# One activation table set for logarithm and exponential, and the head variance's scale and epsilon inside the logarithm

## The chip, the core and the metric

The kernel runs on one core of a Trainium2 chip. The metric is the device time of one execution in microseconds (us). The core has five engines with a queue of instructions each: TensorE (PE in the profile; its weight loads are PEld), VectorE (DVE), ScalarE (ACT), GpSimd (POOL) and SyncE (SP, which here only issues DMAs). Engines meet at semaphores: an instruction adds to one when it is done, another engine waits until a count is reached.

## The reference

The input is 64 images of 96 x 96 and 64 texts of 128 tokens x 192. Each image becomes 36 patch tokens of 192 (one matrix product), the texts' tokens come behind them, so that each of the 64 samples is a sequence of 164 tokens of width 192.

```python
h = concatenate([tok(x, W), txt], axis=1)                 # 64 x 164 x 192
h = h + attn(layernorm(h), ...)                           # attention A
h = h + ffn(layernorm(h), ...)                            # attention L/S, then an MLP with gelu
```

Attention A has 12 heads of 16 and normalises queries and keys per head:

```python
qkv = layernorm(x) @ W_qkv + b_qkv
q, k = layernorm(q, qn_g, qn_b), layernorm(k, kn_g, kn_b) # over the 16 numbers of a head
out = softmax(q @ k.T * 16**-0.5) @ v @ W_proj + b_proj
```

where `layernorm` divides by `sqrt(v + 1e-5)`, `v` being the mean of the squared, centred numbers. The second attention has no such normalisation of heads. It is run in two forms: samples 0 to 31 ("large", L) with all heads, samples 32 to 63 ("small", S) with three masked branches.

## The kernel before

A **unit** is one attention of a pair of samples. There are 32 pairs, and so 64 units: units 0 to 31 are of kind A (attention A), 32 to 47 of kind L, 48 to 63 of kind S. One loop runs over the units (`run_steps`); a second loop then does the MLP of the 32 pairs. In a unit the 2 x 164 rows stand as three chunks: the two texts (128 rows each), and both images' patches in one (100 rows used).

The loop is a software pipeline written out by hand: in `step(n, ...)` of each engine stand parts of unit n - 1 (`ko`: its output), of unit n (`kb`: scores, softmax, product with v), of unit n + 1 (`kf`: its q, k, v and their preparation) and of unit n + 2 (`kp`: loading and normalising its input). Each engine carries out its own `step` strictly in the order written; nothing is planned at run time.

What the change touches is the norm of the heads of an A unit, which is prepared one step ahead (as n + 1). Its chain:

1. TensorE multiplies q and k (L1147), ScalarE copies them out of PSUM (L561) and squares them (L580). The mean was taken out of the weights during set-up, so the squares' mean is the variance.
2. VectorE sums the squares over each head into `hvar`, 128 x 72 (`head_variance`, L894), and in a second instruction multiplies by 1/16 and adds epsilon in place (L897). At the same time GpSimd multiplies q and k by the gains (`gain`, L454), as soon as the squares are there.
3. ScalarE computes `hrstd` = exp(-0.5 ln(hvar)) in two activations (`head_power`, L587 and L589). No table set was chosen by hand. The automatic one puts a table load ahead of each of the two.
4. VectorE refines it by one Newton step in three small instructions, which read `hvar` too (`head_norm`, L905, L908, L910), then multiplies q and k by it (L915) and adds the shifts (L918).
5. ScalarE writes the high half of k (L601) and of q (L610) in 16 bits, VectorE the low halves (L924, L930), and TensorE transposes them for the next step.

What stands around it in `step`, in each engine's order:

- TensorE: the score tiles for the maximum (12 tiles, L1257, in pairs), and between them the output transposes of unit n - 1 (L1326, L1156) and the q, k products of unit n + 1; then the projection of unit n - 1 (L1147), the transposes of the shifted q (L1166, L1169, `shift`), the v products, the score tiles for the exponential (L1257 again), the products with v (L1295, L1313). A score tile uses one of two banks, so tile t waits until VectorE has taken the maximum of tile t - 2.
- VectorE: the maxima of tiles 0 to 7 (L950), `head_variance`, the maxima of tiles 8 to 11, the cast and the remainder of the maximum (L958, L960), the additions of unit n - 1 (L982), a copy of the transposed q (L938), `head_norm`, the statistics of unit n + 2 (L848), k's low half, the normalisation (L879), q's low half, four copies.
- ScalarE: the copies of q and k, the square, the copies of the transposed output (L553), `head_power`, a copy of the transposed q (L616), then the exponentials of the 12 tiles (L626) with the copy of v (L572), k's and q's high halves between them.
- GpSimd: low halves of the output of unit n - 1 (L460, L462), `gain` (L454), `residual` (L445, which waits for the additions of unit n - 1), `clear_shift` (L471), the power for unit n + 2 (L429).

The semaphores of the chain are `s_hvar` (sum done), `s_hve` (scale and epsilon done), `s_hln` (logarithm done), `s_hrstd` (exponential done), `s_newton`.

Of the kernel before, what the change touches and what calls it, by code (L numbers as in the profile page):

```python
# [7 lines left out]
ALU = mybir.AluOpType  # L8
ACT = mybir.ActivationFunctionType
# [9 lines left out]
HD = D // H  # L19
PK = 256  # L20
HID = 4 * D
EPS = 1e-5
# [7 lines left out]
P = 128  # L30
# [21 lines left out]
def at(n, per, k):  # L52


    if isinstance(n, int):
        return n * per + k
    j, off = n
    return j * (2 * per) + (off * per + k)
# [7 lines left out]
def build(nc, a):  # L66
    ctx = ExitStack()
    with ctx:
        def sb(name, shape, dt=F32):
            return ctx.enter_context(nc.sbuf_tensor(name, shape, dt))  # L70

        def sem(name):
            return ctx.enter_context(nc.semaphore(name))
# [52 lines left out]
        shifts = sb("shifts", [P, 2, D])  # L126
        gw = vectors[:, VEC_GW:VEC_GW + 3]
        zeros = sb("zeros", [P, 1])
        carrier = sb("carrier", [P, 1])


# [13 lines left out]
        hvar = sb("hvar", [P, 72])  # L145
        hrstd = sb("hrstd", [P, 72])
# [53 lines left out]
        s_sq, s_hvar, s_hve, s_hrstd = sem("qk_squared"), sem("head_var"), sem("head_var_eps"), sem("head_rstd")  # L200
        s_hln, s_newton = sem("head_log"), sem("head_rstd_refined")
# [29 lines left out]
        def kind(n):  # L231
            if not 0 <= n < UNITS:
                return None
            return "A" if n < PAIRS else "L" if n < PAIRS + LARGE else "S"

        def run_steps(eng, step):

            n = -2
            while n <= UNITS:
                kinds = [kind(n + i) for i in (-1, 0, 1, 2)]  # L240
                end = n
                while [kind(end + i) for i in (-1, 0, 1, 2)] == kinds:
                    end += 1
                pairs = (end - n) // 2
                if n < 2 or n % 2 or pairs < 2:
                    step(n, n % 2, *kinds)
                    n += 1
                else:
                    with eng.Fori(n // 2, n // 2 + pairs) as j:
                        for u in range(2):  # L250
                            step((j, u), u, *kinds)
                    n += 2 * pairs
# [146 lines left out]
        def _(pool):  # L399
# [6 lines left out]
            nc.gpsimd.memset(ones[:, :], 1.0).then_inc(s_cst, 1)  # L406
            nc.gpsimd.memset(neghalf[:, :], -0.5).then_inc(s_cst, 1)
            nc.gpsimd.memset(zeros[:, :], 0.0)

            for t in hin:  # L410
                nc.gpsimd.memset(t[:, 2, :], 0.0)
# [115 lines left out]
        def _(act):  # L527
# [54 lines left out]
            def head_power(n, k):  # L582

                if k != "A":
                    return
                act.wait_ge(s_hve, at(n, 1, 1))
                nc.scalar.activation(hrstd[:, :], hvar[:, :], ACT.Ln).then_inc(s_hln, 1)  # L587
                act.wait_ge(s_hln, at(n, 1, 1))
                nc.scalar.activation(hrstd[:, :], hrstd[:, :], ACT.Exp, scale=-0.5).then_inc(s_hrstd, 1)  # L589

# [57 lines left out]
            def step(n, u, ko, kb, kf, kp):  # L648
# [14 lines left out]
                if kf:  # L663
                    head_power(nx, kf)
# [29 lines left out]
                    rows_copy(n2, xt, s_xtpe, s_xt, 1)  # L694

            act.wait_ge(s_zero, 1)
            run_steps(act, step)

            def mfront(m, u):
# [29 lines left out]
        def _(dve):  # L729
# [12 lines left out]
            V = nc.vector  # L742
# [146 lines left out]
            def head_variance(n, k):  # L889

                if k != "A":
                    return
                dve.wait_ge(s_sq, at(n, 1, 1))
                V.tensor_reduce(out=hvar[:, :], in_=sq[:, :, :, :].rearrange("p a c (h d) -> p (a c h) d", h=H),  # L894
                                op=ALU.add, axis=AX_X).then_inc(s_hvar, 1)
                dve.wait_ge(s_hvar, at(n, 1, 1))
                V.tensor_scalar(hvar[:, :], hvar[:, :], 1.0 / HD, EPS, ALU.mult, ALU.add).then_inc(s_hve, 1)  # L897

            def head_norm(n, k):
                if k != "A":  # L900
                    return
                heads = qk[:, :, :, :].rearrange("p a c (h d) -> p (a c h) d", h=H)

                dve.wait_ge(s_hrstd, at(n, 1, 1))
                V.scalar_tensor_tensor(out=newton[:, :], in0=hrstd[:, :], scalar=-0.5, in1=hrstd[:, :],  # L905
                                       op0=ALU.mult, op1=ALU.mult).then_inc(s_newton, 1)
                dve.wait_ge(s_newton, at(n, 3, 1))
                V.tensor_tensor(newton[:, :], newton[:, :], hvar[:, :], ALU.mult).then_inc(s_newton, 1)  # L908
                dve.wait_ge(s_newton, at(n, 3, 2))
                V.scalar_tensor_tensor(out=hrstd[:, :], in0=newton[:, :], scalar=1.5, in1=hrstd[:, :],  # L910
                                       op0=ALU.add, op1=ALU.mult).then_inc(s_newton, 1)
                dve.wait_ge(s_newton, at(n, 3, 3))

                dve.wait_ge(s_qkg, at(n, 1, 1))
                V.tensor_tensor(heads, heads, hrstd[:, :].unsqueeze(2).to_broadcast([P, 72, HD]),  # L915
                                ALU.mult).then_inc(s_qkn, 1)
                dve.wait_ge(s_qkn, at(n, 1, 1))
                V.tensor_tensor(qk[:, :, :, :], qk[:, :, :, :],  # L918
                                shifts[:, :, :].unsqueeze(2).to_broadcast([P, 2, C, D]),
                                ALU.add).then_inc(s_qkb, 1)  # L920
# [64 lines left out]
            def step(n, u, ko, kb, kf, kp):  # L985
# [15 lines left out]
                if kf:  # L1001
                    head_variance(nx, kf)
# [8 lines left out]
                if kf:  # L1011
                    head_norm(nx, kf)
# [533 lines left out]
```

## Time and profile before

| | us |
|---|---|
| median of 3 runs | 2600.1 |
| lowest, highest of them | 2564.15, 2608.27 |
| the profiled execution | 2593.84 |
| its span | 2591.8 |
| TensorE busy | 2265.6 (87%) |
| VectorE busy | 1892.5 (73%) |
| ScalarE busy | 1379.5 (53%) |
| GpSimd busy | 794.7 (31%) |

The span runs from the first to the last instruction of the profiled execution. Busy is the time in which an engine has an instruction running; a TensorE instruction counts from when it is let in, so that its busy share is no measure of its speed. Set-up fills about the first 90 us, the units the time to about 2015 us, the MLP the rest. TensorE's granted clock is given in shares of 2.4 GHz: 1.00 is 2.4 GHz, 0.50 is 1.2 GHz, and a number between them a stretch with both.

### The profile page before, as it was taken

What the parts mean: (1) busy time and instruction counts of PE and PEld (TensorE: products, weight loads), DVE (VectorE), ACT (ScalarE), POOL (GpSimd) and SP (SyncE); (2) the same over time, 40 slices, a digit from 0 to 9 for tenths busy, and PEclk for the clock granted to TensorE, in tenths of its full rate; (3) what the DMA queues carried; (4) which work ended last, traced back from release to release, by engine and by line L of the source; (5) the groups of instructions that cost most, each with busy time, mean ns of one, the idle gap of its engine ahead of it and who ended that gap; (6) DMA issues with size and microseconds to landing.
All of it is one profiled execution on the core that took longest, in us unless ns stands there. A gap on an engine that the chain in (4) does not pass through costs nothing.

```text
span 2591.8 us, 71026 instructions
## 1 busy us (share of the span) xinstructions
PE 2265.6 (87%) x27392; PEld 1526.0 (59%) x27392; DVE 1892.5 (73%) x4276; ACT 1379.5 (53%) x2530; POOL 794.7 (31%) x791
## 2 busy tenths in 40 slices
PE   5498888888888889899999999999998688988988
PEld 3255555555555555566566666666665466766666
DVE  5767777777777776776666666666665599888887
ACT  0366666666666665656556556555555233444444
POOL 1222222222223232222122222222221365555554
PEclk9788899999999897899889999988998699999999
DMA  2000000000000000000000000000000122111110
GB/s 68 10 15 16 18 23 23 18 18 18 18 18 18 18 18 18 19 25 24 18 18 27 18 24 25 20 23 23 18 18 15 55 74 69 57 40 39 35 39 17
DMA packets 50286, 69.93 MB, mean 27 GB/s; under 512 B 5136, under 2 KB 29200, under 8 KB 50192
## 3 DMA queue, kind: packets, MB, share of 16 engines
q1 hardware_dynamic: 50192, 68.62, 8.1%
q8 instruction: 66, 1.08, 0.2%
q14 instruction: 28, 0.23, 0.0%
HBM read 41.66 MB, written 26.94 MB: 26 GB/s over the span
## 4 chain that ended last, share of the span: by engine, by line
PE 59%; issue 14%; ACT 9%; DVE 9%; POOL 7%; DMA 0%; ACTq 0%; POOLq 0%; DVEq 0%; SPq 0%
PE bank L1257 15%; PE bank L1147 14%; PE bank L1166 7%; PE bank L1295 5%; POOL probs L510 4%; PE bank L1313 4%; PE bank L1169 4%; PE bank L1326 3%; ACT probs L626 3%; PE bank L1145 3%; DVE negmax L950 2%; DVE hvar L894 2%; POOL resb L498 2%; ACT sq L580 1%; POOL rstd L488 1%
## 5 line engine op out<-in xcount | busy, mean ns | idle before, releaser
L950 DVE TENSOR_REDUCE negmax<-bank 128x3 f32<-128x492 f32 (+1 forms) x768 | 479.9, 664 | 276.7 <-PE bank L1257 268.6
L626 ACT ACTIVATE probs<-bank 128x492 f32<-128x492 f32 (+1 forms) x768 | 410.9, 592 | 59.3 <-PE bank L1257 57.1
L1257 PE MATMUL bank<-kT,qT 64*128 64x164 f16 (+3 forms) x3072 | 278.6, 247 | 116.2 <-DVE negmax L950 79.9
L1257 PE MATMUL bank<-qT,kT 64*128 64x164 f16 (+3 forms) x3072 | 304.8, 242 | 62.5 <-ACT probs L626 48.1
L712 ACT ACTIVATE gT<-bank,b_fc 128x384 f32<-128x384 f32 x384 | 200.5, 578 | 240.8 <-PE bank L1440 229.2
L1257 PEld LDWEIGHTS bank<-kT,qT 64*128 64x128 f16 (+3 forms) x3072 | 143.5, 100 | 266.4 <-DVE negmax L950 140.4
L1257 PEld LDWEIGHTS bank<-qT,kT 64*128 64x128 f16 (+3 forms) x3072 | 155.7, 98 | 208.0 <-ACT probs L626 149.3
L510 POOL TENSOR_TENSOR probs<-gT,probs 128x384 f16<-128x384 f32 x192 | 180.0, 937 | 230.3 <-DVE probs L1075 229.7
L1461 PE MATMUL bank<-w_fc,probs 128*128 128x192 f16 (+2 forms) x3456 | 220.1, 223 | 16.3 <-POOL probs L510 16.3
L460 POOL TENSOR_TENSOR os_<-on,os_ 128x192 f16<-128x192 f32 x64 | 35.1, 548 | 644.5 <-ACT os_ L646 644.5
L1461 PEld LDWEIGHTS bank<-w_fc,probs 128*128 128x128 f16 x3456 | 207.8, 98 | 31.1 <-DVE outb L1064 17.4
L561 ACT ACTIVATE qk<-bank 128x384 f32<-128x384 f32 x192 | 94.4, 492 | 199.2 <-PE bank L1147 199.2
L1440 PE MATMUL bank<-mT,w_fc_S 128*128 128x384 f16 (+2 forms) x1056 | 179.8, 325 | 19.8 <-DVE mT L1052 13.6
L938 DVE COPY qT<-bank 128x984 f16<-128x984 f16 x128 | 85.9, 671 | 137.6 <-PE bank L1169 136.1
L1075 DVE CAST probs<-gT 128x384 f16<-128x384 f32 x384 | 149.6, 404 | 44.6 <-ACT gT L712 41.2
L637 ACT ACTIVATE oT<-bank 128x384 f32<-128x384 f32 x128 | 63.2, 494 | 216.1 <-PE bank L1313 216.1
L1295 PE MATMUL bank<-probs,v 128*32 128x164 f32 x3072 | 169.0, 324 | 0.0
L429 POOL TENSOR_TENSOR rstd<-ve,neghalf 128x6 f32<-128x6 f32 x64 | 90.0, 1406 | 253.8 <-DVE ve L855 253.8
L1078 DVE TENSOR_TENSOR probs<-gT,probs 128x384 f16<-128x384 f32 x192 | 162.6, 847 | 6.6
L1166 PE MATMUL bank<-idh,qs 128*128 128x128 f16 x1536 | 157.1, 250 | 4.1 <-DVE kT L943 2.7
L616 ACT ACTIVATE qT<-bank 128x984 f16<-128x984 f16 x64 | 63.4, 991 | 178.5 <-PE bank L1169 178.5
L1147 PE MATMUL bank<-w_qkv_A,xt 128*128 128x384 f16 (+1 forms) x960 | 157.0, 300 | 0.0
(202 smaller groups left out, 4372.2 us busy)
## 6 DMA issues: line engine op xcount, KB each, us to landing
h_scratch<-outb SPq DMA_DIRECT2D x32, 288.0 KB, 2.1
hin<-h_scratch SPq DMA_DIRECT2D x32, 288.0 KB, 2.8
x_scratch<-outb SPq DMA_DIRECT2D x32, 288.0 KB, 2.1
x2in<-x_scratch SPq DMA_DIRECT2D x32, 288.0 KB, 2.8
h1in<-h_scratch SPq DMA_DIRECT2D x32, 288.0 KB, 3.1
hin<-in_txt SPq DMA_DIRECT2D x32, 192.0 KB, 2.5
out<-outb SPq DMA_DIRECT2D x32, 192.0 KB
patches<-in_patches SPq DMA_DIRECT2D x32, 100.0 KB, 2.2
```

Of the source, the lines that this page charges most:

```text
L510: nc.gpsimd.tensor_tensor(gL[i][:, t, :], gT[:, t, :], gH[i][:, t, :], ALU.subtract).then_inc(m_glo, 1)
L626: nc.scalar.activation(probs[0:rows, c, heads_of(g), :], SE[t % 2][0:rows, 0:HG * SEQ].rearrange("p (h s) -> p h s", h=HG), ACT.Exp).then_ ...
L712: nc.scalar.activation(gT[:, t, :], bank[t % 3][:, 0:C * P], ACT.Gelu, bias=b_fc1[:, row, t:t + 1], scale=1.0 / WS).then_inc(m_g, 1)
L950: V.tensor_reduce(out=negmax[0:rows, c, heads_of(g)], in_=SM[t % 2][0:rows, 0:HG * SEQ].rearrange("p (h s) -> p h s", h=HG), op=ALU.max, a ...
L1075: V.tensor_copy(gH[i][:, t, :], gT[:, t, :]).then_inc(m_gh, 1)
L1078: V.tensor_tensor(gL[i][:, t, :], gT[:, t, :], gH[i][:, t, :], ALU.subtract).then_inc(m_gle, 1)
L1147: last = mm(out, lhs[:, t, :], w[:, slot, cols], start=i == 0 and bias is None, stop=i == 4)
L1166: tr(half(TP[b])[:, t * SEQ:t * SEQ + TXT], src[:, H * b + 2 * t:H * b + 2 * t + 2, :].rearrange("p a k -> p (a k)"), idh[:, :])
L1257: last = mm(bank_of[t % 2][q:q + m, cols], lhs[r:r + BLK, h // 2, o:o + m], rhs[r:r + BLK, h // 2, SEQ * b:SEQ * (b + 1)], start=True, sto ...
L1295: mm(SM[b][q:q + 32, g * SEQ:(g + 1) * SEQ], v1[u][:, b, h, :], probs[:, b, h, :], start=g == 0, stop=False, tile_position=(0, q), skip_gr ...
L1440: last = mm(o, w_fc1[k][0:r, slot, cols], mT[0:r, xtile, :], start=i == 0, stop=i == len(passes) - 1)
L1461: last = mm(yacc[c][:, 0:ch], g[i][:, t, c * P:(c + 1) * P], w[:, slot, t, :], start=first, stop=br == last_branch(k) and t == NHT - 1 and ...
```

## The change

The logarithm takes the raw sum of squares and applies the scale 1/16 and the epsilon itself, by the scale and bias of the activation (the bias is a new tile `epsilon`, set once). So it waits for `s_hvar`, no more for `s_hve`. VectorE's multiply-add on `hvar` is taken out of `head_variance` and put at the head of `head_norm`, behind a wait for the logarithm (which reads the same tile), since the Newton step still needs the scaled variance. Ahead of the loop over the units, ScalarE is told to load the table set that holds both the logarithm and the exponential; the automatic placement then finds both functions in the loaded set.

```diff
--- before.py
+++ after.py
@@ -126,6 +126,7 @@
         shifts = sb("shifts", [P, 2, D])
         gw = vectors[:, VEC_GW:VEC_GW + 3]
         zeros = sb("zeros", [P, 1])
+        epsilon = sb("epsilon", [P, 1])
         carrier = sb("carrier", [P, 1])
 
 
@@ -406,6 +407,7 @@
             nc.gpsimd.memset(ones[:, :], 1.0).then_inc(s_cst, 1)
             nc.gpsimd.memset(neghalf[:, :], -0.5).then_inc(s_cst, 1)
             nc.gpsimd.memset(zeros[:, :], 0.0)
+            nc.gpsimd.memset(epsilon[:, :], EPS)
 
             for t in hin:
                 nc.gpsimd.memset(t[:, 2, :], 0.0)
@@ -583,8 +585,9 @@
 
                 if k != "A":
                     return
-                act.wait_ge(s_hve, at(n, 1, 1))
-                nc.scalar.activation(hrstd[:, :], hvar[:, :], ACT.Ln).then_inc(s_hln, 1)
+                act.wait_ge(s_hvar, at(n, 1, 1))
+                nc.scalar.activation(hrstd[:, :], hvar[:, :], ACT.Ln, bias=epsilon[:, 0:1],
+                                     scale=1.0 / HD).then_inc(s_hln, 1)
                 act.wait_ge(s_hln, at(n, 1, 1))
                 nc.scalar.activation(hrstd[:, :], hrstd[:, :], ACT.Exp, scale=-0.5).then_inc(s_hrstd, 1)
 
@@ -694,6 +697,7 @@
                     rows_copy(n2, xt, s_xtpe, s_xt, 1)
 
             act.wait_ge(s_zero, 1)
+            nc.scalar.preload_act_table_set("natural_log_exp_and_others")
             run_steps(act, step)
 
             def mfront(m, u):
@@ -893,14 +897,15 @@
                 dve.wait_ge(s_sq, at(n, 1, 1))
                 V.tensor_reduce(out=hvar[:, :], in_=sq[:, :, :, :].rearrange("p a c (h d) -> p (a c h) d", h=H),
                                 op=ALU.add, axis=AX_X).then_inc(s_hvar, 1)
-                dve.wait_ge(s_hvar, at(n, 1, 1))
-                V.tensor_scalar(hvar[:, :], hvar[:, :], 1.0 / HD, EPS, ALU.mult, ALU.add).then_inc(s_hve, 1)
 
             def head_norm(n, k):
                 if k != "A":
                     return
                 heads = qk[:, :, :, :].rearrange("p a c (h d) -> p (a c h) d", h=H)
 
+                dve.wait_ge(s_hln, at(n, 1, 1))
+                V.tensor_scalar(hvar[:, :], hvar[:, :], 1.0 / HD, EPS, ALU.mult, ALU.add).then_inc(s_hve, 1)
+                dve.wait_ge(s_hve, at(n, 1, 1))
                 dve.wait_ge(s_hrstd, at(n, 1, 1))
                 V.scalar_tensor_tensor(out=newton[:, :], in0=hrstd[:, :], scalar=-0.5, in1=hrstd[:, :],
                                        op0=ALU.mult, op1=ALU.mult).then_inc(s_newton, 1)
```

## Rows read from the trace of the kernel before

**Rows 1.** The page, part 4: shares of the chain that ended last, by engine.
```profile
PE 59%; issue 14%; ACT 9%; DVE 9%; POOL 7%; DMA 0%; ACTq 0%; POOLq 0%; DVEq 0%; SPq 0%
```

**Rows 2.** Windows: span, busy us (instructions) of PE, PEld, DVE, ACT, POOL; granted clock; DMA.
```profile
123.13:1107.54 984.41, 871.82 (x10712) 569.44 (x10713) 726.07 (x1517) 624.10 (x1110) 263.63 (x246) 0.90 0.06 19
...
1107.54:1968.26 860.72, 800.51 (x10605) 523.73 (x10603) 577.81 (x1395) 491.84 (x931) 197.08 (x217) 0.94 0.07 22
...
323.75:846.28 522.53, 459.98 (x5884) 302.40 (x5882) 397.56 (x834) 343.80 (x613) 144.82 (x136) 0.94 0.06 19
...
508.40:511.80 3.40, 3.40 (x35) 2.85 (x34) 2.72 (x9) 0.65 (x2) 1.71 (x2) 0.53 0.22 87
...
846.28:880.75 34.47, 31.27 (x346) 20.06 (x345) 23.53 (x49) 20.22 (x37) 8.54 (x8) 0.80 0.05 17
```

**Rows 3.** Waits of 323 to 847: who <- for whom, us in total, times, longest.
```profile
PE bank L1257 <- DVE negmax L950: 34.4, 17, 2.0
```

**Rows 4.** Timeline of VectorE, one A unit: start, us, line and operation, [idle before].
```profile
502.92 1.35 DVE L894 TENSOR_REDUCE hvar<-sq 128x72 f32<-128x1152 f32 x1 [0.15 <-ACT sq L580]
...
504.30 1.33 DVE L897 TENSOR_SCALAR hvar<-hvar 128x72 f32<-128x72 f32 x1
...
505.55 2.58 DVE L950 TENSOR_REDUCE negmax<-bank 100x3 f32<-100x492 f32 x4
...
510.73 0.58 DVE L905 SCALAR_TENSOR_TENSOR newton<-hrstd 128x72 f32<-128x72 f32 x1
...
511.66 0.23 DVE L910 SCALAR_TENSOR_TENSOR hrstd<-newton,hrstd 128x72 f32<-128x72 f32 x1
...
513.32 1.36 DVE L918 TENSOR_TENSOR qk<-qk,shifts 128x1152 f32<-128x1152 f32 x1
```

**Rows 5.** Timeline of TensorE, the same unit.
```profile
503.55 0.68 PE L1156 MATMUL bank<-idh,os_ 128*128 128x128 f16 x9
...
506.26 1.16 PE L1257 MATMUL bank<-kT,qT 64*100 64x164 f16 x12 [2.04 <-DVE negmax L950]
...
507.36 1.82 PE L1147 MATMUL bank<-w_prj_A,ou 128*128 128x192 f16 x15
...
508.97 0.85 PE L1166 MATMUL bank<-idh,qs 128*128 128x128 f16 x6
```

**Rows 6.** The tile hvar, whole span: count, duration min/median/max, first and last start.
```profile
L897 DVE TENSOR_SCALAR hvar<-hvar x32: 1267/1327/1330, 92.2 to 1071.9; 128x72 f32<-128x72 f32 x32
```

**Rows 7.** Timeline of GpSimd (POOL), the same unit.
```profile
502.96 2.62 POOL L454 TENSOR_TENSOR qk<-qk,gains 128x1152 f32<-128x1152 f32 x1 [0.49 <-ACT sq L580]
...
509.82 1.40 POOL L445 TENSOR_TENSOR resb<-hin,vectors 128x576 f32<-128x576 f32 x1 [4.25 <-DVE outb L982]
...
511.23 0.31 POOL L471 TENSOR_TENSOR qs<-zeros 128x72 f16<-128x72 f32 x1
```

**Rows 8.** Timeline of ScalarE, the same unit.
```profile
504.10 1.19 ACT L553 ACTIVATE ou<-bank 128x768 f16<-128x768 f16 x2 [0.99 <-PE bank L1156]
...
505.31 1.28 ACT L587 ACT_TABLE_LOAD   x1
...
508.17 0.26 ACT L589 ACTIVATE hrstd<-hrstd 128x72 f32<-128x72 f32 x1
...
511.19 0.99 ACT L616 ACTIVATE qT<-bank 128x984 f16<-128x984 f16 x1 [2.75 <-PE bank L1169]
...
515.07 1.20 ACT L601 ACTIVATE ks<-qk 128x1152 f16<-128x1152 f32 x1
```

**Rows 9.** Lines of ScalarE: count | busy us, mean ns | idle before, releaser.
```profile
L587 ACT ACT_TABLE_LOAD x32 | 41.1, 1283 | 0.6
```

**Rows 10.** Timeline of TensorE, an L unit.
```profile
1161.21 1.41 PE L1147 MATMUL bank<-w_prj_L,ou 128*128 128x192 f16 x15
...
1162.60 0.51 PE L1166 MATMUL bank<-idh,qs 128*128 128x128 f16 x6
```

**Rows 11.** Timeline of VectorE, unit 0 of kind A.
```profile
95.38 0.23 DVE L905 SCALAR_TENSOR_TENSOR newton<-hrstd 128x72 f32<-128x72 f32 x1 [1.90 <-ACT hrstd L589]
```

## The prediction

> **What bounds the kernel now.** I read the page first: the chain that ended last lies mostly on TensorE, with ScalarE and VectorE at a small share each [rows 1]. So a saving on another engine counts only where TensorE waits for it. The change touches only the units of the first kind (A, 32 of 64), so I cut the loop at its first shift instruction of each unit. From 123.13 to 1107.54 us lie 31 A units, 31.75 us each on the mean; from 1107.54 to 1968.26 the next 31 (nearly all L and S) take 27.77 each, at a higher granted clock [rows 2]. An A unit's usual length, read from the steady stretch 323.75 to 846.28 (17 units), is 30.7 us [rows 2].
>
> In that same stretch the waits show where TensorE stands still longest: 17 times, once a unit, for VectorE's maximum, 2.0 us each [rows 3]. One unit in order of time shows why. VectorE sums the squared heads at 502.92, then runs the small multiply-add of the head variance from 504.30 for 1.33 us, and only at 505.55 the maxima of the last four score tiles [rows 4]. TensorE has done its nine transposes at 503.55 and restarts at 506.26 [rows 5]. The multiply-add is the odd one: it has 72 columns, as the later step at 511.66 that takes 0.23 us [rows 4], but in all 32 units it lasts about 1.33 [rows 6]. GpSimd's product with the gains begins at 502.96 and lasts 2.62, so it ends at 505.58, and the multiply-add ends 0.05 later [rows 4, 7]. The short instruction is not computing, it is kept out by GpSimd. The sum of squares before it ran beside the same GpSimd instruction at its plain length, and the maxima read PSUM.
>
> By the Trainium skill (SBUF — State Buffer, section "SBUF: two separate sides") VectorE and GpSimd lock a shared pair of ports against each other for a whole instruction; two-port modes and instructions with two SBUF inputs are those concerned. The trace agrees with it at 504.30.
>
> **The multiply-add leaves its place.** The maxima can start at about 504.30 instead of 505.55: 1.25 us. Everything else that TensorE needs there is ready: the ou copies on ScalarE end at 505.29 [rows 8], while the last two score tiles, started at 505.01, take 1.16 us and keep TensorE until about 506.2 [rows 5]. So the whole 1.25 us counts. It applies to the 31 units whose variance stands among another unit's maxima (all but unit 0): 31 x 1.25 = 38.8 us.
>
> **It comes back in front of the Newton steps.** An instruction is added on VectorE there. Unhindered it costs what the step at 511.66 does, 0.23 us, with its gap some 0.27. GpSimd's residual sum is running (509.82, 1.40 us, end 511.22), and the first Newton step ends at 511.31 after 0.58 us [rows 4, 7]: that one is already held up, and the multiply-add would take over its wait rather than add one. The bounds: 0.27 us (less is excluded, an instruction is added), and 1.40, the residual's full length. What waits for the result is ScalarE's k copy at 515.07; the last VectorE step before it ends at 513.32 + 1.36 = 514.68 [rows 4, 8]. So 0.39 us of cover: cost 0 at 0.27, and at most 1.40 - 0.39 = 1.0 us a unit. I take 0, since the nearest row, the held Newton step, says that the wait is shared. The new wait for the logarithm costs nothing in the loop: ScalarE has it by about 506, VectorE asks after 510. Behind that wait on VectorE's queue stand Newton, k low, the next input's statistics and its normalisation; they move by the same 0.27.
>
> **The table loads.** 64 loads of 1.28 us go, two a unit [rows 9]. In a unit they run from 505.31 to 508.17, and behind the exponential at 508.17 ScalarE is idle 2.75 us until TensorE's transposes are there [rows 8]. After the change TensorE comes 1.25 us sooner, and ScalarE 2.57 sooner. Price on the path: 0; the cover is TensorE's projection and transposes. If that cover fell away, 2.57 us would show. The logarithm's scale and bias, whatever they add, lie in the same idle time; the one new memset and the one preload are set-up.
>
> By the Trainium skill (ScalarE: Activation LUTs, section "What ACT_TABLE_LOAD costs") a switch is the load of 1283 ns and a drain of 1380. The load agrees with the trace [rows 9], the drain does not: from the end of the ou copies at 505.29 to the end of the exponential at 508.43 are 3.14 us, filled by two loads and two activations of 0.26 [rows 8]. With the page's figure two switches would cost 5.3 us a unit, 165 us in 31 units; by the rows they cost none.
>
> **The clock.** From 508.40 to 511.80 TensorE is granted 0.53, that is mostly 1.2 GHz, after its longest idle stretch [rows 2, 5]; each of the 17 steady units has such a stretch. In an L unit, with no multiply-add and hardly any idle time, the same projection takes 1.41 instead of 1.82 us and six transposes 0.51 instead of 0.85 [rows 5, 10]. All at 2.4 GHz would give 0.41 + 2 x 0.34 = 1.09 us a unit. The second part is not all to be had: the k copy waits for VectorE, which keeps its distance from the projection's end, so of 0.68 only 0.39 - 0.27 = 0.12 is left. 0.53 us a unit, 16 us in 31. Bounds: 0, and more, because 7 or so of the 31 units have a second, long stretch (846.28 to 880.75: 34.47 us at a clock of 0.80 [rows 2]). I take 16, since TensorE's idle time shrinks from 2.04 to 0.8 us, nearer to the L unit.
>
> **Unit 0** has no cover: VectorE waits 1.90 us for the exponential, until 95.38 [rows 11]. Without loads the exponential would be there at about 92.8, but the gains end at 93.43 and the residual may hold the next step until 94.8. Between 0.5 and 1.9; I take 1.2.
>
> Sum: 38.8 + 16.4 + 1.2 = 56.4 us. The profiled execution took 2593.84 us (span 2591.8): 2537. It lies 6 us under the median of the three runs, 2600.1, which scatter from 2564 to 2608; the same sum from the median gives 2544. I say 2540.
>
> **The rivals.**
> - *The stall goes and the clock stays* (chance 0.2). The stretches at 1.2 GHz come in A units with little else in common than a rhythm; less idle time need not end them. 2593.8 - 40 = 2554. For it: L units too have such stretches. Against it: they have fewer.
> - *The stall moves to the Newton steps* (0.13). GpSimd starts the shift's clearing at 511.23, right behind the residual [rows 7]; if VectorE is held by both, the k copy is late, and with it all exponentials behind it in ScalarE's queue. At the upper price of 1.0 us in 31 units: 2554 + 31 = 2585. The lock rule named above is what would do it.
> - *The clock stays up all through the A units* (0.16). Then a unit is 30.7 - 1.25 - 0.53 = 28.9 against the mean 31.75: 31 x 2.85 = 88 us, 2505. For it: without the long stretches the A mean is that low; against it, L and S still have several.
> - *The loads were on the path* (0.02): 31 x 2.57 = 80 us more, 2474. Against it the idle time of 2.75 us behind them.
> - *Slower* (0.04): TensorE's new rhythm brings the long 1.2 GHz stretch into more units. Place: the second half of a unit, as in the one from 846.28. Price 34.47 - 30.7 = 3.8 us each. From 40 / 3.8 = 11 more such units on the kernel is slower than before; with 20 more it takes 2554 + 76 = 2630.
> - *The change doesn't do what it says* (0.03): the automatic loads still come in each unit. Since they are hidden, the time is the forecast's, but for unit 0.
>
> **How the numbers follow.** The forecast itself has 0.42. Two per cent, about what a measurement of this kernel can tell from no change, is 52 us: 2548. The forecast lies on the faster side with some 0.3, the clock case with all of its 0.16, the rest adds 0.06: faster 0.52. The stall-only case, the moved stall and the forecast's upper part lie within: 0.45. Over 2% slower is only the far end of the clock rival: 0.03. The range takes in the good clock case at its low end and the moved stall at most of its price: 2500 to 2580.
>
> **What would show it.** In the profile after: no table load inside the loop, and ScalarE's idle time before the qT copy grown from 2.75 to 4 us or more (loads hidden). The maxima following the sum of squares at once, TensorE's wait for them under 1 us (first term). The multiply-add in its new place at 0.2 to 0.6 us, ending with the residual, and the first Newton step down to 0.23 (second term); both long, with ScalarE waiting for the k copy, would be the moved stall. The projection at 1.41 and a granted clock above 0.90 between the first and the last A unit (clock term). The forecast is wrong if A units stay above 30.5 us.

## The result and the profile after

The changed kernel takes 2619.2 us (median of 10 runs, 2592.7 to 2633.0), the kernel before 2591.9 (10 runs, 2564.2 to 2616.6). The ratio is 1.0129, with a 95% interval of 1.0074 to 1.0183: slower by 1.3%, where 2540 us had been forecast. (The ratio is of the fast executions alone, so it is not the quotient of the two medians, 1.0105.) The profiled execution after took 2602.83 us with a span of 2601.0. One execution of each kernel was profiled, so that all counts of units below are of one execution.

The mean granted clock of the whole span is on record for more executions than these two. The kernel before had 0.914 to 0.941 in 51 executions, the changed kernel 0.896 to 0.918 in 12. Where the two meet, the changed kernel is the faster one: the kernel before took 2620.35 and 2621.58 us at 0.917, the changed one 2592.68 at 0.918. It does save time, and loses more than that by the clock.

The first view is again the one by stretches, cut at the first shift instruction of each unit: the first 31 A units, the next 31 units, one A unit at full clock, one with a long 1.2 GHz stretch, and that stretch itself. Columns as in [rows 2]: length, busy time of five engines, granted clock, DMA.

```profile
121.38:1128.46 1007.08, 924.83 (x10712) 577.74 (x10713) 699.48 (x1518) 552.44 (x1050) 271.77 (x246) 0.85 0.06 18
1128.46:1975.26 846.80, 784.46 (x10602) 515.12 (x10600) 576.53 (x1396) 492.19 (x931) 197.10 (x217) 0.96 0.07 22
483.48:512.46 28.98, 25.97 (x349) 16.77 (x347) 22.39 (x50) 17.80 (x34) 8.91 (x8) 1.00 0.06 21
449.34:483.48 34.14, 31.47 (x349) 19.39 (x347) 22.79 (x50) 17.91 (x34) 8.91 (x8) 0.80 0.05 17
461.00:474.70 13.70, 13.53 (x140) 7.69 (x141) 4.77 (x11) 4.71 (x12) 1.42 (x2) 0.50 0.00 0
```

The 31 A units now take 1007.08 us, 32.49 each, against 984.41 and 31.75 before [rows 2]: 22.7 us more, at a granted clock of 0.85 instead of 0.90. The next 31 units, whose code is the same, take 846.80 against 860.72; in the twelve traces in which these units' code is the same, this stretch takes anything from 846.3 to 870.3 us, so the 13.9 us are not put down to the change. Set-up with unit 0 is 1.75 us shorter, the rest behind the units 2.2 longer, and together that is the 9.2 us by which the spans differ.

The second thing to see is that the A units come in two kinds. One at full clock takes 28.98 us. The other has the same instructions and takes 34.14, and inside it TensorE is granted 0.50 for 13.7 us. Seven of the 31 units have no such stretch, three a short one, and 21 have 10 us or more of it, most of them the 13.7. Before, no unit was free, but only 7 had a long one, and the usual unit had a short stretch of 3.4 us and took 30.7 [rows 2].

One unit of the second kind in order of time, VectorE first (start, us, line, operation):

```profile
445.45 1.35 DVE L898 TENSOR_REDUCE hvar<-sq 128x72 f32<-128x1152 f32 x1 [0.16 <-ACT sq L582]
446.73 2.58 DVE L955 TENSOR_REDUCE negmax<-bank 100x3 f32<-100x492 f32 x4
...
451.39 0.96 DVE L907 TENSOR_SCALAR hvar<-hvar 128x72 f32<-128x72 f32 x1
452.39 0.27 DVE L910 SCALAR_TENSOR_TENSOR newton<-hrstd 128x72 f32<-128x72 f32 x1
...
454.61 1.36 DVE L923 TENSOR_TENSOR qk<-qk,shifts 128x1152 f32<-128x1152 f32 x1
```

GpSimd in the same unit:

```profile
450.89 1.41 POOL L447 TENSOR_TENSOR resb<-hin,vectors 128x576 f32<-128x576 f32 x1 [2.77 <-DVE outb L987]
452.25 0.31 POOL L473 TENSOR_TENSOR qs<-zeros 128x72 f16<-128x72 f32 x1
```

The stall between the maxima is gone: the last four follow the sum of squares at once (before: [rows 4]). The multiply-add stands in front of the Newton steps and takes 0.96 us (the median of the 32 is 0.85). It ends at 452.35, GpSimd's residual sum at 452.30: it is held up by that one as it was by the gains before. The first Newton step behind it is down to 0.27.

ScalarE in the same unit:

```profile
448.13 0.26 ACT L592 ACTIVATE hrstd<-hrstd 128x72 f32<-128x72 f32 x1
451.49 0.99 ACT L619 ACTIVATE qT<-bank 128x984 f16<-128x984 f16 x1 [3.09 <-PE bank L1174]
...
456.00 1.16 ACT L604 ACTIVATE ks<-qk 128x1152 f16<-128x1152 f32 x1 [0.59 <-DVE qk L923]
```

No table load stands in the loop any more. The idle time ahead of the qT copy is 3.09 us (before 2.75 [rows 8]). But the k copy at 456.00 now waits 0.59 us for VectorE's last step, which it did not before.

TensorE in the same unit, and under it the same products with v in the unit at full clock:

```profile
447.44 1.16 PE L1262 MATMUL bank<-kT,qT 64*100 64x164 f16 x12 [0.64 <-DVE negmax L955]
448.54 1.41 PE L1152 MATMUL bank<-w_prj_A,ou 128*128 128x192 f16 x15
...
457.69 0.85 PE L1262 MATMUL bank<-qT,kT 64*128 64x164 f16 x6 [0.87 <-ACT probs L629]
...
466.01 1.35 PE L1318 MATMUL bank<-probs,v 36*32 36x164 f32 x24
...
468.00 1.35 PE L1318 MATMUL bank<-probs,v 36*32 36x164 f32 x24
```

```profile
498.15 0.79 PE L1318 MATMUL bank<-probs,v 36*32 36x164 f32 x24
...
499.28 0.79 PE L1318 MATMUL bank<-probs,v 36*32 36x164 f32 x24
```

TensorE waits 0.64 us for the maxima, not 2.04, and its projection takes 1.41 us, not 1.82 [rows 5]. In the second half it waits 0.87 us at 457.69 for an exponential, and from 461.0 on it runs at 1.2 GHz: the 24 small products with v take 1.35 us instead of 0.79. In the unit at full clock the same wait was there too, with 0.71 us (at 491.67), so the wait by itself does not tell the two kinds apart.

The waits of the whole A stretch (who <- for whom, us in total, times, longest):

```profile
PE bank L1262 <- ACT probs L629: 40.3, 61, 1.0
...
PE bank L1262 <- DVE negmax L955: 20.7, 32, 0.9
...
ACT ks L604 <- DVE qk L923: 15.3, 30, 0.7
```

The wait for the maxima fell from 2.0 us [rows 3] to 20.7 / 32 = 0.65, and the one for VectorE ahead of the k copy is in 30 units, 0.5 us each. In the kernel before it was in one:

```profile
ACT ks L601 <- DVE qk L918: 0.2, 1, 0.2
```

### The profile page after: what moved, and what is told of

It is laid out like the page before. It is cut to its first block, busy times and chain, and to the rows that moved or that the text cites. A ratio compares the mean times of both kernels' runs of the same rounds, so it can differ in the third digit from the quotient of the medians.

```text
span 2601.0 us, 70994 instructions
## 1 busy us (share of the span) xinstructions
PE 2305.7 (89%) x27392; PEld 1527.3 (59%) x27392; DVE 1864.9 (72%) x4276; ACT 1303.5 (50%) x2466; POOL 802.4 (31%) x792
## 4 chain that ended last, share of the span: by engine, by line
PE 56%; issue 14%; DVE 13%; ACT 8%; POOL 7%; DMA 0%; POOLq 0%; ACTq 0%; DVEq 0%; SPq 0%
PE bank L1262 15%; PE bank L1152 11%; PE bank L1171 7%; PE bank L1300 5%; PE bank L1318 4%; POOL probs L512 4%; PE bank L1331 4%; PE bank L1174 3%; DVE negmax L955 3%; PE bank L1150 2%; ACT probs L629 2%; DVE qk L920 2%; DVE qk L923 2%; POOL resb L500 2%; ACT sq L582 1%
## 5 line engine op out<-in xcount | busy, mean ns | idle before, releaser
L1262 PE MATMUL bank<-qT,kT 64*128 64x164 f16 (+3 forms) x3072 | 317.0, 249 | 77.9 <-ACT probs L629 62.4
L1262 PEld LDWEIGHTS bank<-qT,kT 64*128 64x128 f16 (+3 forms) x3072 | 161.4, 101 | 233.0 <-ACT probs L629 168.5
L1466 PEld LDWEIGHTS bank<-w_fc,probs 128*128 128x128 f16 x3456 | 207.8, 98 | 30.7 <-DVE outb L1069 16.9
L1080 DVE CAST probs<-gT 128x384 f16<-128x384 f32 x384 | 155.8, 420 | 44.4 <-ACT gT L716 40.9
L1300 PE MATMUL bank<-probs,v 128*32 128x164 f32 x3072 | 181.7, 344 | 0.0
L431 POOL TENSOR_TENSOR rstd<-ve,neghalf 128x6 f32<-128x6 f32 x64 | 99.0, 1547 | 263.4 <-DVE ve L859 263.4
L1152 PE MATMUL bank<-w_qkv_A,xt 128*128 128x384 f16 (+1 forms) x960 | 167.0, 312 | 0.0
L1083 DVE TENSOR_TENSOR probs<-gT,probs 128x384 f16<-128x384 f32 x192 | 157.3, 819 | 6.6
L1171 PE MATMUL bank<-idh,qs 128*128 128x128 f16 x1536 | 149.1, 242 | 5.6 <-DVE kT L948 2.4
```

Of the source, the lines that this page charges most:

```text
L1080: V.tensor_copy(gH[i][:, t, :], gT[:, t, :]).then_inc(m_gh, 1)
L1083: V.tensor_tensor(gL[i][:, t, :], gT[:, t, :], gH[i][:, t, :], ALU.subtract).then_inc(m_gle, 1)
L1152: last = mm(out, lhs[:, t, :], w[:, slot, cols], start=i == 0 and bias is None, stop=i == 4)
L1171: tr(half(TP[b])[:, t * SEQ:t * SEQ + TXT], src[:, H * b + 2 * t:H * b + 2 * t + 2, :].rearrange("p a k -> p (a k)"), idh[:, :])
L1262: last = mm(bank_of[t % 2][q:q + m, cols], lhs[r:r + BLK, h // 2, o:o + m], rhs[r:r + BLK, h // 2, SEQ * b:SEQ * (b + 1)], start=True, sto ...
L1300: mm(SM[b][q:q + 32, g * SEQ:(g + 1) * SEQ], v1[u][:, b, h, :], probs[:, b, h, :], start=g == 0, stop=False, tile_position=(0, q), skip_gr ...
```

## The experiments

Two theories stood against each other. **Clock theory**: the change saves the work that was forecast, but the shorter unit meets the long 1.2 GHz stretch in its second half far more often, and that takes back more than it saved. **Rivals**: the table set or the logarithm's bias costs the time, or the moved multiply-add and its wait do so by themselves, as work and waiting. Each run below is compared with the kernel before on the same chip. Where units are counted, they were cut at the shift's cast and the time at 1.2 GHz in each was added up; "long" is 9.5 us or more. A row of stretches is always the first 31 A units.

**The table set alone.** The kernel before with the one line `preload_act_table_set("natural_log_exp_and_others")`.

> The kernel before with the joint table set chosen once and nothing else moved: the multiply-add of the variance stays between the maxima. Theory (the loads were hidden, the clock does the rest): the 64 loads are gone, ScalarE's idle time before the qT copy grows by 2.6 us a unit, and the time stays that of the kernel before within 0.5 per cent; A units stay at 30.7 us with one short 1.2 GHz stretch each. Rival (the joint set or the missing loads themselves cost the time): 1.3 per cent slower, as the changed kernel.

2598.1 us, ratio 1.0044 (1.0002 to 1.0087). The lines of ScalarE show the two loads that are left, and the A stretch is the one of before (32.01 us a unit, 8 long ones, none free):

```profile
L697 ACT ACT_TABLE_LOAD x1 | 1.3, 1283 | 10.0 <-POOL v L423 10.0
L713 ACT ACT_TABLE_LOAD x1 | 1.3, 1283 | 0.0
```

```profile
123.13:1115.48 992.35, 879.17 (x10712) 574.31 (x10713) 727.01 (x1518) 547.52 (x1050) 264.86 (x246) 0.90 0.06 18
```

64 loads, 82 us of ScalarE's time, were worth nothing, as forecast. The interval lies just above 1, so that a small loss by the table set is not excluded.

**The move alone.** The changed kernel without that line.

> The changed kernel without the choice of the table set, so that two loads a unit come back. Theory: as the changed kernel, 1 to 1.5 per cent slower than before, since the moved multiply-add alone sets the rhythm of the units; loads are hidden. Rival (the table set does it): the time of the kernel before or better, by up to 40 us.

2609.5 us, ratio 1.0063 (1.0015 to 1.0111). The loads are back, and the units show the pattern of the changed kernel almost number by number (free ones at 28.98, most long ones at 33.98 to 34.15; 22 long, mean 32.56):

```profile
122.30:1131.64 1009.34, 927.25 (x10712) 578.52 (x10713) 699.37 (x1519) 632.16 (x1110) 271.56 (x247) 0.84 0.06 18
```

So the pattern comes with the moved multiply-add. But the ratio is only half of the changed kernel's 1.0129, and below the 1 to 1.5 per cent expected. The intervals overlap, and the profiles show no difference but the loads; whether the table set adds a few tenths of a per cent stays open. The logarithm's bias is not the cause: it makes the logarithm of 72 columns longer (355 ns instead of 263) inside ScalarE's idle time, and it is in all the versions below that are faster than the kernel before.

**The stall given back.** The changed kernel with a useless instruction where the multiply-add stood:

```diff
                                 op=ALU.add, axis=AX_X).then_inc(s_hvar, 1)
+                if later(n, 1):
+                    V.tensor_reduce(out=spare[:, :], in_=sq[:, :, :, :].rearrange("p a c (h d) -> p (a c h) d", h=H),
+                                    op=ALU.add, axis=AX_X)
```

> The changed kernel with a second, useless sum of squares (1.35 us on VectorE) where the multiply-add stood, so that TensorE again waits 2 us for the maxima. It only adds work. Clock theory (rhythm): each A unit has its short 1.2 GHz stretch back and loses most long ones; units at 30.7 to 31 us, time about that of the kernel before, 2585 to 2605, and below the changed kernel's 2619. Rival (the loss of the changed kernel is the wait of the k copy): 31 times 1.3 us on top of the changed kernel, 2655.

2601.3 us, ratio 1.0041 (0.9998 to 1.0083): with 31 more instructions of 1.35 us on VectorE it is no slower than the changed kernel. Its ratio lies under that one's, but the intervals overlap a little, so that a gain is likely and not shown. TensorE's wait is back, and the usual unit too:

```profile
510.45 1.16 PE L1266 MATMUL bank<-kT,qT 64*100 64x164 f16 x12 [1.93 <-DVE negmax L959]
...
541.04 1.16 PE L1266 MATMUL bank<-kT,qT 64*100 64x164 f16 x12 [1.90 <-DVE negmax L959]
```

```profile
123.01:1122.76 999.75, 889.03 (x10712) 576.77 (x10713) 729.39 (x1549) 547.31 (x1050) 270.49 (x246) 0.88 0.06 18
```

11 units are long (21 without the stall), the mean is 32.25. The rival's price, 40 us on top, did not come. But the expectation that most long units would go was met only in part: the kernel before has 7. As the only evidence this would be weak.

**More work where the clock falls, and elsewhere.** The changed kernel with three matmuls whose result nobody reads, ahead of k's transposes:

```diff
+            def fill(n, k, count):
+                pe.wait_ge(s_v, at(n, 2, 2))
+                for i in range(count):
+                    mm(G0[:, 0:2 * D], xt[:, 0, 0, :], w_qkv[k][:, 0, 0:2 * D], start=True, stop=True)
...
+                if kf == "A" and kb:
+                    fill(nx, kf, 3)
                 if kf:
                     k_transposes(nx)
```

> The changed kernel with three extra matmuls of 128x128 on 384 columns in each A unit's second half, ahead of the transposes of k, written to a bank whose content is no longer read: pure additional work for TensorE, about 0.16 us each at full clock. Clock theory: the long stretch of 1.2 GHz goes from most A units, which then take 29.3 to 29.8 us; the kernel gets 60 to 90 us faster than the changed one, about 2520 to 2560, although it does more. Rival (the loss is a wait or work): 31 times 0.5 us slower than the changed kernel, about 2635.

2513.9 us, ratio 0.9713 (0.9652 to 0.9773). No A unit is long, 14 are free, the mean is 29.65:

```profile
121.44:1040.42 918.98, 830.57 (x10805) 539.49 (x10806) 695.18 (x1518) 548.02 (x1050) 271.88 (x246) 0.97 0.06 20
```

93 more matmuls made the kernel about 100 us faster than the changed one, 2514 us where 2520 to 2560 had been expected. TensorE hardly waited ahead of them (1.3 us in total), so it is not a new wait that helps. The same three ahead of the third product for q and k instead (with a wait on `s_qk`):

> The changed kernel with three extra matmuls of the same size in each A unit, but ahead of the third product for q and k, where TensorE is densely busy anyway. Clock theory: no help there; the long 1.2 GHz stretches stay, and the matmuls cost 0.3 to 0.5 us a unit: 2615 to 2640. Rival (any extra matmul helps): 2514, as at the other place.

2647.2 us, above the 2615 to 2640 expected; ratio 1.0234 (1.0081 to 1.0387), a wide interval from four executions. 27 units are long (21 without the matmuls), a free one takes 29.47, half a microsecond more than the changed kernel's:

```profile
119.84:1163.35 1043.51, 952.65 (x10802) 592.04 (x10803) 700.56 (x1519) 553.86 (x1050) 271.60 (x247) 0.83 0.05 18
```

So it is not extra work as such that helps, but work at that place. This pair carries the verdict: with the same added work the long stretches are 0 or 27, and the time is 2514 or 2647. Whether it is the work itself that keeps the clock up there, or the half microsecond by which it puts off what follows, no run separates.

**The same matmuls in the kernel before.**

> The kernel before with the same three extra matmuls at the same place in each A unit. Clock theory: the 7 or so long 1.2 GHz stretches of the 31 A units go (about 4 us each), the short ones behind the multiply-add's stall stay in each unit, and the matmuls cost up to 0.5 us a unit: the mean unit goes from 31.75 to about 31.2, the time to 2565 to 2595, so it does not get down to the 2514 that the changed kernel reached with them. Rival (the extra matmuls help for another reason than the changed kernel's long stretches): the same gain as there, about 100 us.

2595.2 us, ratio 1.0005 (0.9961 to 1.0048), the upper edge of what was expected. The long stretches go there too (7 before, none now), the short one stays in nearly every unit, and the usual unit takes 31.0 to 32.0 us instead of 30.7, so that the mean is 31.54 and not the 31.2 expected:

```profile
124.31:1102.07 977.76, 860.33 (x10805) 567.48 (x10806) 728.75 (x1517) 623.47 (x1110) 265.92 (x246) 0.93 0.06 19
```

The gain of 100 us is thus special to the changed kernel, which has the long stretches to lose.

**The multiply-add taken away altogether.** The Newton steps can take scale and epsilon themselves, since -0.5 r² (v/16 + e) = (-r²/32)(v + 16 e):

```diff
-                dve.wait_ge(s_hln, at(n, 1, 1))
-                V.tensor_scalar(hvar[:, :], hvar[:, :], 1.0 / HD, EPS, ALU.mult, ALU.add).then_inc(s_hve, 1)
-                dve.wait_ge(s_hve, at(n, 1, 1))
...
-                V.scalar_tensor_tensor(out=newton[:, :], in0=hrstd[:, :], scalar=-0.5, in1=hrstd[:, :],
+                V.scalar_tensor_tensor(out=newton[:, :], in0=hrstd[:, :], scalar=-0.5 / HD, in1=hrstd[:, :],
...
-                V.tensor_tensor(newton[:, :], newton[:, :], hvar[:, :], ALU.mult).then_inc(s_newton, 1)
+                V.scalar_tensor_tensor(out=newton[:, :], in0=hvar[:, :], scalar=HD * EPS, in1=newton[:, :],
+                                       op0=ALU.add, op1=ALU.mult).then_inc(s_newton, 1)
```

> The changed kernel with the multiply-add taken out of its new place too: scale and epsilon are folded into the first two Newton instructions, which exist anyway. Rival theory (the moved wait is the loss: the multiply-add of 0.85 to 0.96 us in front of Newton makes the k copy late by 0.6 us): that wait goes, units without a 1.2 GHz stretch take 28.6 us instead of 28.98, and the kernel ends faster than before by 30 us or more. Clock theory (the shorter unit meets the long 1.2 GHz stretch in its second half more often): work per unit falls by the same 0.3 to 0.4 us, but most A units keep the long stretch and take 33 to 34 us, and the time stays within 1 per cent of the changed kernel's, 2595 to 2625.

2562.8 us, ratio 0.9868 (0.9831 to 0.9906). The time is the one that the rival gave (30 us or more faster than before), and the clock theory's 2595 to 2625, with long stretches in most units, was missed. But the rival's reason for it, the shorter wait in itself, makes only a small part. A free unit takes 28.71 instead of 28.98, only 0.27 less, as the clock theory had it; but the long units fell from 21 to 14, and the mean unit from 32.49 to 30.99: of these 1.50 us only 0.27 are less work or waiting, the rest is the clock's. The short wait did matter, through the clock. VectorE's first two Newton steps:

```profile
445.01 1.00 DVE L907 SCALAR_TENSOR_TENSOR newton<-hrstd 128x72 f32<-128x72 f32 x1
446.04 0.23 DVE L910 SCALAR_TENSOR_TENSOR newton<-hvar,newton 128x72 f32<-128x72 f32 x1
```

```profile
121.67:1082.38 960.71, 881.48 (x10708) 557.36 (x10709) 691.29 (x1488) 551.70 (x1050) 271.42 (x247) 0.89 0.06 19
```

The first one now bears the hold-up by GpSimd's residual sum itself, 1.00 us (median 0.86), and ScalarE's k copy still waits 0.25 us for VectorE:

```profile
ACT ks L604 <- DVE qk L921: 7.4, 29, 0.3
```

The next step follows from that: GpSimd is idle for 9 to 14 us at the end of its step, so the residual sum of A units goes there.

```diff
                     gain(plus(n, 1), kf)
-                    residual(plus(n, 1), 1 - u, kf)
+                    if kf != "A":
+                        residual(plus(n, 1), 1 - u, kf)
                     clear_shift(plus(n, 1))
...
                     lows(plus(n, 2), xn, xs, s_xhi, s_xlo)
+                if kf == "A":
+                    residual(plus(n, 1), 1 - u, kf)
```

> The changed kernel with the multiply-add folded into the Newton steps and GpSimd's residual sum of A units moved to the end of its step, no extra matmuls. It takes the remaining hold-up of the first Newton step away, and with it the last 0.2 us by which the k copy is late. If less waiting in a unit's second half is what keeps the clock up, at most as many units with a long stretch as the fold alone had (14 of 31), and 2540 to 2565. If the rhythm alone decides, the number is not to be foretold, and the time may lie on either side of the fold's 2563.

2505.0 us, ratio 0.9658 (0.9571 to 0.9745), 35 us below the range given: I had counted only what the wait costs in itself. The first Newton step takes 0.23 us, ScalarE's k copy waits for VectorE no more, a unit without any 1.2 GHz stretch takes 28.43 us, and 4 units are long; mean 29.37.

```profile
450.58 0.23 DVE L910 SCALAR_TENSOR_TENSOR newton<-hrstd 128x72 f32<-128x72 f32 x1
450.84 0.28 DVE L913 SCALAR_TENSOR_TENSOR newton<-hvar,newton 128x72 f32<-128x72 f32 x1
```

```profile
119.49:1030.03 910.54, 836.10 (x10712) 541.74 (x10713) 677.74 (x1487) 546.02 (x1050) 260.03 (x247) 0.95 0.06 20
```

TensorE's waits for an exponential in that stretch, 40.3 us in the changed kernel, are down to

```profile
PE bank L1263 <- ACT probs L632: 24.7, 60, 0.7
```

**Both together.** The fold with the three matmuls:

> The fold with the three extra matmuls ahead of the transposes of k in A units, the residual left where it is. Expected: no long stretches, units at 28.9 to 29.3 us, 2500 to 2515; if the residual's place was worth anything in the earlier combination, slower than that one (2518), otherwise equal or faster.

2510.7 us, ratio 0.9669 (0.9594 to 0.9743), as expected. The fold with the residual moved and the matmuls:

> The version the experiments point to: the changed kernel with the multiply-add folded into the Newton steps, GpSimd's residual sum of A units moved to the end of its step (so that it holds up none of VectorE's Newton steps), and the three extra matmuls. Expected: A units without any 1.2 GHz stretch at 28.6 to 29.0 us, mean below 29.3, time 2490 to 2510, faster than the changed kernel with the matmuls alone (2514). If the matmuls alone give all there is, it stays at 2514.

2517.7 us, ratio 0.9724 (0.9605 to 0.9844), slower than the 2490 to 2510 expected and not faster than the matmuls alone (2514): once the matmuls are there, moving the residual sum gives nothing more. And the fold with its three matmuls and three more at the head of every unit, where TensorE waits for the maxima:

> As the fold with three extra matmuls, and three more in every unit of all kinds ahead of the last two score tiles for the maximum, where TensorE stands idle 0.64 us anyway. Clock theory: the short stretches at the head of the units go too, at no cost in work: A units at 28.9 on the mean, L and S units from about 27.5 to 26.7, time 2460 to 2500. Rival (short stretches cost nothing, or the extra work costs as much): as without them, 2500 to 2520.

2503.6 us, ratio 0.9645 (0.9573 to 0.9717), which is in the rival's range (2500 to 2520) and just outside the clock theory's (2460 to 2500); with the second-half ones in L and S units too,

> As the last, with the second-half matmuls in L and S units too. If L and S units still have long stretches at 1.2 GHz, they go, and it is up to 15 us faster than without; if they have none by then, it is up to 31 x 0.3 = 10 us slower.

2506.4 us, ratio 0.9652 (0.9580 to 0.9724). The A stretch and the next 31 units of the run before this last:

```profile
120.73:1023.00 902.27, 829.29 (x10900) 531.36 (x10901) 689.38 (x1487) 549.35 (x1050) 271.76 (x247) 0.99 0.06 20
1023.00:1873.26 850.26, 786.33 (x10698) 504.88 (x10696) 576.88 (x1396) 492.64 (x930) 197.27 (x217) 0.98 0.07 22
```

The clock is at 0.99 and 0.98 and the time hardly moved: 29.11 us an A unit, 27.43 an L or S unit, not the 26.7 that I expected. With the clock up, the extra matmuls cost about what they give: an L or S unit without a 1.2 GHz stretch takes 26.5 to 26.6 us in the changed kernel, 27.0 to 27.1 with three more matmuls and 27.4 to 27.5 with six. All the versions from 2504 to 2518 us have overlapping intervals. The one without any useless work, fold and moved residual sum, is the one to keep: 3.4% faster than the kernel before, and between 4 and 5% faster than the changed one.

## Why the prediction was wrong

- **The multiply-add leaves its place**: right. The wait for the maxima fell by 1.4 us, 1.25 had been put down.
- **It comes back in front of Newton**: the mechanism was right (it takes over the hold-up by the residual sum), the cost of 0 was not. The clock paragraph had the reason: with the projection at full clock TensorE's and ScalarE's side comes sooner by more than VectorE's. Counted from the sum of squares, ScalarE was ready for the k copy 2.2 us sooner than before and VectorE's last step ended 1.2 sooner; the difference is more than the 0.39 us of cover. The k copy waits 0.5 us. A unit at full clock is 0.27 us shorter with the multiply-add folded away, and 0.55 with the residual sum moved too: that is what the hold-up costs directly.
- **The table loads**: right, by the run with the table set alone. ScalarE's idle time grew only to 3.09 us where 4 had been named as the sign: the loads went (2.57 us), but with the stall gone and the projection and transposes at full clock TensorE came about 2 us sooner as well.
- **A unit at full clock**: 30.7 - 1.25 - 0.53 = 28.9 was forecast, 28.98 measured. That it fits to 0.1 us is in part luck: the stall gave 0.15 us more than was put down, and the hold-up, put at 0, cost at least 0.27.
- **Unit 0**: 1.2 us had been put down; set-up with unit 0 ended 1.75 sooner (121.38 instead of 123.13).
- **The clock term** is the step that failed. I took +16 us of gain, with 0 as the lower bound, from the argument that less idle time brings fewer stretches. It held for the short stretch at the unit's head and not for the long one. Against the usual units the 31 A units saved 31 x (30.7 - 28.98) = 53 us; the stretches beyond that usual unit grew from 31 x (31.75 - 30.7) = 33 us to 31 x (32.49 - 28.98) = 109. 76 lost, 53 won, 23 us slower, as the A stretch shows (1007.08 against 984.41).
- **The slower rival** was this mechanism, at its place and with its point: from 11 more long units on the kernel is slower. It was 14 more (21 against 7). Its price was low, 3.8 us for what measured 34.14 - 28.98 = 5.2: it was taken against the usual unit, which had a short stretch of its own, and not against one at full clock. Its chance of 0.04 was the real error. [rows 2] had it: all of the 31.75 - 30.7 was the clock's, and 17 units in a row at 30.7, each with the same short stretch, were a rhythm, which a change of the unit's length might break. The lower bound of 0 rested on the falling idle time alone, and that gave no ground for it. The slip in the rival on the loads (2474 was counted from 2554; from the forecast it is 2460) changed nothing.
- **The stall moves to the Newton steps**: half right. The wait is there at half its upper price; the run without the multiply-add shows that it works mainly through the clock (14 long units instead of 21), so its price could not be had from the length of the wait.

What stays open: which unit gets a long stretch and which doesn't. The runs show that 0.3 us less waiting, or half a microsecond more work, in the second half makes the long stretches fewer, and that the same work elsewhere makes them more; they give no rule from which the number of units could be forecast.

## What to carry to other kernels

Where TensorE's clock changes inside a loop, look at the iterations one by one before pricing a change: if the usual one carries a regular 1.2 GHz stretch, a shorter iteration can fall into a worse pattern, as here, and the clock term needs a bound on both sides. A 72-column VectorE instruction that takes 1.3 us and ends with a GpSimd instruction was held up by it here; moving it moved the hold-up, folding it away left half of the k copy's wait, and moving the GpSimd instruction as well got rid of it. Table loads behind which ScalarE is idle were worth nothing.

## What the runs showed of the hardware

Three matmuls a unit that compute nothing of use took about 100 us off the changed kernel's 2619 (ratio to the kernel before 0.9713 instead of 1.0129), and the same three at another place took none off (1.0234). A unit with 13.7 us at 1.2 GHz took 34.14 us, the same instructions at full clock 28.98. The same units, L and S with unchanged code, took 846.80 and 860.72 us in two executions, at a granted clock of 0.96 and 0.94; the slower one has four units of 30.58 us with 12.2 us at 1.2 GHz, the other none. VectorE's first Newton step (72 columns) took 1.00 us beside GpSimd's residual sum, ending 0.08 us behind it, and 0.23 once that sum stood elsewhere; the sum of squares beside GpSimd's product with the gains kept to 1.35 us in all 32 units. The joint table set served the exponential, the logarithm, the copies and the square with no further load; an exponential of a score tile took 586 ns on the mean with it and 592 before.
